# Grouped attention: paired scores on two row halves, four score banks, one bank for turns

**Trace summary.** One profiled execution on the slowest core, in us unless ns is written; L12 is line 12 of the kernel. 1 busy time (PEld: TensorE's weight loads), 2 busy tenths in 40 slices (PEclk: granted clock), 3 DMA queues, 4 the chain that ended last, 5 costly groups with the idle time before them and its releaser, 6 DMA issues. The chain is left out here.

```text
span 989.9 us, 24949 instructions; the slowest of 8 cores (981.5 to 989.9 us)
## 1 busy us (share of the span) xinstructions
PE 852.4 (86%) x7471; PEld 590.3 (60%) x7471; DVE 674.3 (68%) x1606; ACT 538.1 (54%) x1073; POOL 510.9 (52%) x499
## 2 busy tenths in 40 slices
PE   4998569999999999999899997788877888878898
PEld 3776336656666666666566665645565556557566
DVE  4777387988888889788688886384446566553443
ACT  0244256877768777687676875332223576553321
POOL 6000297797977979779597793112206445421000
PEclk9999789999999999999999999988879899998999
DMA  8201040424616325343361322260320011100000
GB/s 247 70 8 12 4 80 9 77 43 107 121 20 135 76 50 104 75 95 57 94 124 20 64 46 37 63 196 1 106 84 22 18 38 38 23 17 1 2 1 11
DMA packets 144963, 59.30 MB, mean 60 GB/s; under 512 B 123553, under 2 KB 137890, under 8 KB 144450
## 3 DMA queue, kind: packets, MB, share of 16 engines
q1 hardware_dynamic: 144834, 57.71, 26.1%
HBM read 29.90 MB, written 0.52 MB: 31 GB/s over the span
## 5 line engine op out<-in xcount | busy, mean ns | idle before, releaser
L496 POOL TENSOR_TENSOR lo_t<-lo_qc,lo_table 128x256 f32<-128x256 f32 x192 | 170.1, 909 | 65.4 <-ACT lo_qc L818 57.9
L479 POOL TENSOR_TENSOR lo_rn<-lo_ssq,lo_power 128x8 f32<-128x8 f32 x96 | 159.2, 1671 | 12.6 <-DVE lo_ssq L579 12.6
L996 PE MATMUL bank<-lo_wqkv,lo_hT 128*128 128x512 f32 x288 | 148.1, 610 | 8.2 <-ACT lo_sq L826 6.2
L613 DVE TENSOR_TENSOR lo_qr<-lo_t,lo_rn 128x512 f32<-128x512 f32 x96 | 74.5, 776 | 14.3 <-POOL lo_rn L479 6.7
L118 POOL MEMSET n_power<- 128x2 f32 x8 | 0.8, 100 | 159.9 <-POOLq L1299 84.7
L1013 PEld LDWEIGHTS bank<-ident_sb,lo_qr 128*128 128x128 f32 x384 | 42.9, 143 | 62.4 <-issue 62.4
L1013 PE MATMUL bank<-ident_sb,lo_qr 128*128 128x128 f32 x384 | 61.3, 283 | 20.2 <-DVE lo_hu L697 8.7
L592 DVE TENSOR_TENSOR lo_t<-lo_qc,lo_table 128x512 f32<-128x512 f32 x96 | 74.5, 797 | 2.4 <-DVE lo_qr L613 1.9
L818 ACT ACTIVATE lo_qc<-bank 128x512 f32<-128x512 f32 x96 | 57.5, 599 | 23.1 <-PE bank L996 22.6
L570 DVE TENSOR_REDUCE lo_ssq<-lo_sq 128x8 f32<-128x512 f32 x96 | 64.6, 674 | 6.3 <-ACT lo_sq L826 6.2
L508 POOL TENSOR_TENSOR lo_t<-lo_t 128x512 f32<-128x512 f32 x48 | 63.0, 1313 | 8.7 <-DVE lo_t L592 8.6
(11 more groups left out here) (348 smaller groups left out, 1966.2 us busy)
## 6 DMA issues: line engine op xcount, KB each, us to landing
lo_vw<-lo_vtok SPq DMA_DIRECT2D x180, 128.0 KB, 3.4
lo_wqkv<-in_lo_Wqkv_dram SPq DMA_DIRECT2D x36, 256.0 KB, 4.7
rf_W<-in_rf_W_dram SPq DMA_DIRECT2D x2, 2048.0 KB, 11.9
lt_vw<-lt_vtok SPq DMA_DIRECT2D x28, 128.0 KB, 3.0
lo_wo<-in_lo_Wo_dram SPq DMA_DIRECT2D x6, 512.0 KB, 6.4
lo_w<-in_lo_W_dram SPq DMA_DIRECT2D x6, 341.0 KB, 6.1
lt_wqkv<-in_lt_Wqkv_dram SPq DMA_DIRECT2D x12, 128.0 KB, 4.9
lo_w<-in_lo_W_dram SPq DMA_DIRECT2D x6, 192.0 KB, 6.0
```

Of the source, the lines that this page charges most:

```text
L479: pool.tensor_tensor(out=rn[:, n % 4, :], in0=ssq[:, n % 4, :], in1=power[:], op=ALU.pow)\
L496: last = pool.tensor_tensor(out=dst[:, :, o:o + 32], in0=src[:, :, s:s + 32], in1=table[:, i // SEQ % 2, u // 2, row, o:o + 32].unsqueeze( ...
L613: dve.tensor_tensor(out=fresh(qr[:, n % 4, :], HD), in0=fresh(t1[:, n % TB, :], HD), in1=rn[:, n % 4, :].unsqueeze(2).to_broadcast([P, 8, ...
L996: pe.matmul(psum[bank][:], hT[:, i % 2, t * P:(t + 1) * P], wqkv[:, i // SEQ % 2, col:col + CW], start=True, stop=True).then_inc(qkv_ready ...
```

**Old kernel.**

| | us |
|---|---|
| median of 3 runs | 996.78 |
| lowest, highest | 993.03, 1006.67 |
| the profiled execution's own time | 991.49 |
| its span on the slowest core | 989.9 |
| TensorE busy in the span (86%) | 852.4 |
| VectorE busy (68%) | 674.3 |
| ScalarE busy (54%) | 538.1 |
| first to last start of the exponentials, line 1534 | 26.6 to 96.4 |

**Computes.**

```python
# x: (sequences, 256, 128); per core 2 sequences
q  = x @ wq.T + bq
qh = q.reshape(16, sequences, 256, 8)     # a plain reshape: 16 problems of 256 rows by 8 for each sequence
scores = qh @ qh.transpose(0, 1, 3, 2) / sqrt(128)
out = softmax(scores) @ qh
y  = out.reshape(sequences, 256, 128) @ wu.T + bu
```

**Modification.** Row 64 to 71 of qT get a second copy of the 8 channels. scores(u) now does units u and u+1, one on rows 0 to 63 and one on rows 64 to 127, into two of four banks. One bank is left for the turns. VectorE copies the turned blocks of even units, ScalarE those of odd ones. The order of calls changes in all three programs: the turn comes ahead of the scores, and the exponentials run two units ahead.

```diff
-    B_S, B_PT, B_O, B_Q, B_OT, B_V = (0, 1, 5), (2, 3), 4, 6, 6, 7
-    B_FIRST = (B_Q, *B_S[0:2], B_PT[0])
-    AHEAD = len(B_S) - 1
+    B_S, B_PT, B_O, B_Q, B_OT, B_V = (0, 1, 5, 3), 2, 4, 6, 6, 7
+    B_FIRST = (B_Q, *B_S[0:2], B_PT)
+    AHEAD = 2
     PTS = 8
+    HALF = P // 2
...
-        pT_ready = Count(sem("pT"), 1)
+        pT_ready = [Count(sem("pT_even"), 1), Count(sem("pT_odd"), 1)]
...
                 def scores(u):
-                    b, n = u // NI, u % NI
-                    if n == 0:
+                    b = u // NI
+                    if u % NI == 0:
                         pe.wait_ge(q_ready.sem, q_ready.done(b, GR // 2 - 1))
-                    pe.wait_ge(p_ready.sem, p_ready.done(u - len(B_S)))
+                    pe.wait_ge(p_ready.sem, p_ready.done(u + 1 - len(B_S)))
                     for h in range(2):
-                        last = pe.matmul(psum[B_S[u % len(B_S)]][:, h * ROWS:(h + 1) * ROWS],
-                                         qT[:, b % 2, n * ROWS + h * P:n * ROWS + (h + 1) * P],
-                                         qT[:, b % 2, n * ROWS:(n + 1) * ROWS], start=True, stop=True)
-                    last.then_inc(s_ready.sem, 1)
+                        for e in range(2):
+                            rows, n = slice(e * HALF, (e + 1) * HALF), u % NI + e
+                            last = pe.matmul(psum[B_S[(u + e) % len(B_S)]][:, h * ROWS:(h + 1) * ROWS],
+                                             qT[rows, b % 2, n * ROWS + h * P:n * ROWS + (h + 1) * P],
+                                             qT[rows, b % 2, n * ROWS:(n + 1) * ROWS], start=True, stop=True)
+                            if h:
+                                last.then_inc(s_ready.sem, 1)
 
                 def turn_p(u):
-                    pe.wait_ge(pT_ready.sem, pT_ready.done(u - 2))
+                    pe.wait_ge(pT_ready[(u - 1) % 2].sem, pT_ready[(u - 1) % 2].done((u - 1) // 2))
                     pe.wait_ge(p_ready.sem, p_ready.done(u))
                     for kh in range(2):
                         for qh in range(2):
-                            last = pe.transpose(psum[B_PT[u % 2]][:, kh * ROWS + qh * P:kh * ROWS + (qh + 1) * P],
+                            last = pe.transpose(psum[B_PT][:, kh * ROWS + qh * P:kh * ROWS + (qh + 1) * P],
                                                 pr[:, u % 2, qh, kh * P:(kh + 1) * P], ident[:])
                     last.then_inc(pT_ps.sem, 1)
...
@@ TensorE's program @@
-                for u in range(AHEAD):
-                    scores(u)
+                scores(0)
                 turn_v(0)
                 for u in range(UNITS):
-                    if u + AHEAD < UNITS:
+                    turn_p(u)
+                    if u % 2 == 0 and u + AHEAD < UNITS:
                         scores(u + AHEAD)
                     if paired_in(u) is not None:
                         groups(*paired_in(u))
                     if turned_in(u) is not None:
                         turn_v(turned_in(u))
-                    turn_p(u)
                     if u >= 4 and u % 4 == 0:
                         values(u // 4 - 1)
...
@@ VectorE's program @@
                 for u in range(UNITS):
+                    if u % 2 == 0:
+                        copy_pT(u)
                     if u + AHEAD < UNITS:
                         row_max(u + AHEAD)
+                        negated(u + AHEAD)
                     if paired_in(u) is not None:
                         groups(*paired_in(u))
                     if turned_in(u) is not None:
                         copy_v(turned_in(u))
-                    copy_pT(u)
-                    if u + AHEAD < UNITS:
-                        negated(u + AHEAD)
...
@@ ScalarE's program @@
+                def copy_pT(u):
+                    act.wait_ge(o_ready.sem, o_ready.done((u - PTS) // 4))
+                    act.wait_ge(pT_ps.sem, pT_ps.done(u))
+                    act.activation(pT[:, u % PTS].rearrange("p h k -> p (h k)"), psum[B_PT][:], ACT.Copy)\
+                       .then_inc(pT_ready[1].sem, 1)
...
-                exponentials(0)
+                for u in range(AHEAD):
+                    exponentials(u)
                 for u in range(UNITS):
-                    if u + 1 < UNITS:
-                        exponentials(u + 1)
+                    if u % 2:
+                        copy_pT(u)
+                    if u + AHEAD < UNITS:
+                        exponentials(u + AHEAD)
                     if u >= 4 and u % 4 == 0:
                         copy_o(u // 4 - 1)
...
@@ grouped_weights @@
-    wt[:, :, :8] = wq.T.reshape(CH, 16, 8)
+    wt[:, :, :8] = wt[:, :, 64:72] = wq.T.reshape(CH, 16, 8)
-    bt[:8] = bq.reshape(16, 8).T
+    bt[:8] = bt[64:72] = bq.reshape(16, 8).T
```

More of the change, by code:

```diff
@@ L1383, in values @@
                     pe.wait_ge(ob_ready.sem, ob_ready.done(q - 1))
-                    pe.wait_ge(pT_ready.sem, pT_ready.done(4 * q + 3))
+                    for odd in range(2):
+                        pe.wait_ge(pT_ready[odd].sem, pT_ready[odd].done(2 * q + 1))
                     for kh in range(2):
@@ L1479, in copy_pT @@
                     dve.wait_ge(pT_ps.sem, pT_ps.done(u))
-                    dve.tensor_copy(pT[:, u % PTS].rearrange("p h k -> p (h k)"), psum[B_PT[u % 2]][:])\
-                       .then_inc(pT_ready.sem, 1)
+                    dve.tensor_copy(pT[:, u % PTS].rearrange("p h k -> p (h k)"), psum[B_PT][:])\
+                       .then_inc(pT_ready[0].sem, 1)
                 def divide(q):
```

**Outcome.** Change in run time: +1.9%.

| | before | after |
|---|---|---|
| median, us (8 runs each) | 996.43 | 1018.86 |
| lowest, highest | 993.03, 1012.50 | 1011.84, 1042.17 |
| ratio, with its 95% interval | | 1.0194 (1.0143 to 1.0245) |
| profiled execution: own time, span of the slowest core | 991.49, 989.9 | 1018.87, 1017.3 |
| TensorE, VectorE, ScalarE busy in that span | 852.4, 674.3, 538.1 | 871.9, 669.9, 546.4 |

By the ratio the change costs 19.3 us, 1.94% of 996.43, with an interval that reaches across 2%. In some executions the cores of one die take longer at a lower clock (in the profile after, cores 0 to 3, behind the attention); the ratios leave these out, and a kernel with too few others is given by its median and its trace alone. On cores 4 to 7 what follows the attention took 877.6 us on average before and 875.6 after, so on these cores the loss is all in the attention.

The account below looks back on a forecast made before the run. The prediction took a loop of dependent steps across engines to bound the attention after its first eight units: 1.7 us more per four units, 10 over 24, about 1007 us in all. It forecast 1006 us, 80% range 992 to 1021.

Parts of the forecast that it names:

- the loop, not the engines' work, sets the pace: Attention after the first eight units: the new order's longer chain of waits outweighs saved engine work, ending slightly slower.
- The length of the loop: Attention, per pair: turn to scores, scores, maximum, negation, exponentials, ScalarE's copy and four hand-overs in a row, 4.2 us.
- Three terms: In a pair's loop: turn to scores 0.44 us, scores 1.03, ScalarE's 512-column copy 0.60, with hand-overs of about 0.1 each.
- The output copy: On ScalarE ahead of the turn's copy in every second pair: an estimated 0.4 us, from its half width.
- Where it acts: The 24 attention units without projections: four units take 8.8 us against 7.08, 10 us more over all 24.
- the first eight units come out even: Attention units that also carry the second sequence's projections: VectorE loses copies but gains waits, counted as no net change.
- the sum: Whole kernel: 1.7 us more per four units over 24 units, 10 us added to 996.8, about 1007 us.
- the row halves overlap: Scores on TensorE: if both 64-row halves run at once, two units cost what one did, saving about 0.5 us a unit.
- without overlap each pair has 1.03 us more in its loop: Scores in the attention, if halves do not overlap: each of 16 pairs takes another 1.03 us, total about 1023 us.
- The way to the other side: Attention loop closes earlier, halves overlapping and the copy ahead of the exponentials' wait; TensorE's 0.5 us partly shows, about 990 us.

**Why the prediction was right in kind and short in size.**

By the ratio, 1.0194, the change cost 19.3 us of 996.43 (the median after is 1018.86); forecast were 1006 us, some 10 more than before, and most likely a change within 2%. The measured 1.94% is barely that, and its interval, 1.43 to 2.45%, leaves it open. The main cause is a loop of dependent steps that the new order of calls and the single turn bank close: at full clock it made four units take 9.13 us where TensorE's own pace had been 7.08. (A turn is TensorE's transposition of one unit's exponentials; a pair is the two units whose scores are called together.) Giving the turns two banks and calling the scores ahead of the turn again, with half rows and ScalarE's copies kept, brought four units to 7.14 us and the kernel back to 998.31 us, ratio 1.0005 (0.9970 to 1.0040).

- **That the loop, not the engines' work, sets the pace: right.** It was forecast as turn, scores, maximum, negation, exponentials, ScalarE's copy of the neighbouring unit, next turn. The trace after has exactly that chain. In every second pair TensorE idles 2.1 to 2.2 us until that copy; in the others the values and the turn back fill most of that time. Each part was also undone alone. With two turn banks and the new order four units took 8.2 us and the attention ended at 112.4 us; with the old order and one bank it was 7.64 and 113.6, with both undone 7.14 and 108.7, against 9.13 and 124.0 with neither. The turn ahead of the scores alone, put into the kernel before, gave 8.34 us for four units.
- **The length of the loop: 4.2 us forecast for a pair, 4.43 measured.** Three terms were too small: from the turn's start to the scores' it is 0.56, not 0.44; from there to the maximum 1.23, not 1.13; from ScalarE's copy to the turn 0.85, not 0.70. One was too large: from the exponentials to the copy it is 0.73, not 0.84, as the copy starts before they end. The output copy adds 0.27 to every second pair, not 0.4. So four units lose 2.05 us, not 1.7.
- **Where it acts: 24 units forecast, about 20 measured.** Units 8 to 11 take as long as before (10.0 and 9.9 us in the means of the cores). That the first eight units come out even was right: their two fours take 11.1 and 12.4 us before, 11.2 and 12.2 after, in the same means. This error and the one in the length cancel: 6 x 1.7 = 10.2 us were forecast, and at full clock the loop costs about 5 x 2.05 = 10.3. That these two agree is luck.
- **The step that failed is a term left out, the clock: the sum gave 10 us, where the attention alone grew by 14.7.** It took every TensorE duration at full clock. In the loop TensorE idles, and its granted clock, 1.00 from 68 to 98 us on every core before, is 0.83 to 0.89 there in the mean; scores and values stand in the loop at 1.98 and 1.86 us in place of 1.14 and 1.07, and four units take 10.2 to 10.7 us. With useless matmuls in the idle time the clock was back at 1.00, four units at 9.13 to 9.15, and the attention ended 3.4 us earlier. With either part of the loop undone alone, the clock stayed at 1.00 over the same 30 us. About 1 us of the 14.7 is in neither count. Of the Trainium skill, the page "TensorE: Matmul & The Clock Gate", section "What's actually happening", says that the throttled state is the default and activity releases it. The run with the useless matmuls agrees: core 5 shows 1.00 from 74 to 84 us, where it had 0.84.
- **That the row halves overlap: right**, 1.14 us for two units' scores against 1.03 for one's. Of the Trainium skill, the page "TensorE: Matmul & The Clock Gate", section "The mechanism", says that tiles of the array on different row groups overlap. This trace agrees.
- **That without overlap each pair has 1.03 us more in its loop: wrong.** With scores on all 128 rows four units took 9.65 us, or 0.26 more a pair, as the maximum waits only for the first of the two units. On the four cores that kept full clock there, the attention ended at 122.7 us, no later than the 124.0 with half rows.
- **The way to the other side, the copy slipping in ahead of the exponentials, did not happen:** ScalarE's program has a fixed order, and the copy stood behind them in every pair read.

What stays open: the last 4 to 5 us between the attention's 14.7 and the 19.3 of the slowest core. In the traces, cores 4 to 7 take no longer after the attention (877.6 us before, 875.6 after). Of the five executions behind the ratio, the one in which every core had a mean granted clock of 0.94 or more took 1011.84 us, 15.4 above the median before; in the other four (1014.66 to 1025.14 us) some cores had 0.91 to 0.93. A lower clock on some cores would fit the rest, but whether the change brings it on was not tested.

**What to carry to other kernels.**

Before work is taken off the engine that sets the pace, follow one unit from engine to engine through the new order of calls and add up the loop, hand-overs included; if the loop is longer than the busy time per turn, the saved work turns into waits. The call that starts a long chain (here the scores) belongs ahead of the call that waits for one, and a buffer between two engines is worth a second bank as long as the chain behind it is in the loop. Here the fourth score bank was taken from the turns, and with three score banks and two for the turns four units fell from 9.13 to 8.2 us. The Trainium skill, page "TensorEngine Tiling (Array Packing)", section "Gotcha 1: PSUM Pressure", says that different row tiles write to different PSUM banks.

**What the runs showed of the hardware.**

Adding matmuls that compute nothing made a stage shorter: with one or three of 128 x 256 in TensorE's idle stretch of each pair, its busy time in a 10 us window went from 7.12 to 8.58 us, its granted clock from 0.84 to 1.00, and the attention ended 3.4 us earlier. The 0.84 is a mean over a window in which the clock goes between two levels, 2.4 and 1.2 GHz: from 83 to 86 us the same core shows 0.50, and single rows show the lower level by their length (scores of 1.98 us against 1.14). Between 64 and 104 us the longest idle stretches of TensorE in the rows read were 2.1 to 2.3 us, one in every four units.
